# Attention edges: sums of weighted rows by one scan over eight columns-first tiles

## The diff under test

Eight rows are weighted at a time, and the product is laid out by columns: for each of the 256 columns a carry and eight values. One scan of 2304 elements (state x factor + value) sums a part; the factor of a column's carry position is zero, so that the scan starts again there. ScalarE writes the factors, spread over all columns, into PSUM, and copies the sums back into rows. A part's last sums are copied to the next part's carries. There are three part buffers in SBUF and one for the factors. A superblock is stored in two halves of 16 rows, and GpSimd's wait for VectorE is gone.

```diff
-    NQ, B, W = SBT // 4, 3, SBT + 1
+    PT, B, W = 8, 3, SBT + 1
+    NP = SBT // PT
...
-        wv = [pb(c, f"wv{k}_{n}", [P, 4, D]) for k in range(2)]
-        same = sb(c, f"same_g{n}", [P, SBT])
-        acc = sb(c, f"acc_g{n}", [P, D])
+        wt = [sb(c, f"wt{k}_{n}", [P, D, PT + 1]) for k in range(3)]
+        factor = pb(c, f"factor_{n}", [P, D, PT + 1])
...
-                    for k in range(1, NQ + 1):
-                        eng.wait_ge(s_sum.sem, s_sum.at(s, k))
+                    for k in range(2):
+                        eng.wait_ge(s_back.sem, s_back.at(s, 2 * k + 2))
                         eng.nop(nofuse=True)
-                        eng.dma_start(out_v[s * NQ + (k - 1), :, :, :], gb[:, p, 4 * k - 4:4 * k, :]).then_inc(s_st[p].sem, 16)
+                        half = slice(k * SBT // 2, (k + 1) * SBT // 2)
+                        eng.dma_start(out_v[s * 2 + k, :, :, :], gb[:, p, half, :]).then_inc(s_st[p].sem, 16)
...
-                    eng.wait_ge(s_sum.sem, s_sum.at(s, 1, back=2))
...
+                    def factors(k):
+                        eng.wait_ge(s_scan.sem, s_scan.at(s, k))
+                        y = q.samep[:, bass.ds(s * SBT + PT * k, PT)]
+                        eng.activation(factor[:, :, 1:], bc(y, 1, [P, D, PT]), ACT.Copy).then_inc(s_fac.sem, 1)
...
+                    factors(0)
                     eng.wait_ge(s_den.sem, s_den.at(s))
                     for k, y in enumerate((dn, mm_)):
                         ins = eng.activation(gb[:, p, :, D + k * H:D + (k + 1) * H], y[:, :, 1:].rearrange("p h t -> p t h"), ACT.Copy)
                     ins.then_inc(s_seg.sem, 1)
+                    for k in range(NP):
+                        eng.wait_ge(s_scan.sem, s_scan.at(s, k + 1))
+                        if k + 1 < NP:
+                            factors(k + 1)
+                        eng.activation(gb[:, p, PT * k:PT * k + PT, 0:D], wt[(NP * p + k) % 3][:, :, 1:].rearrange("p c t -> p t c"),
+                                       ACT.Copy).then_inc(s_back.sem, 1)
...
-                    k_acc = own(eng.tensor_tensor(acc[:, :].rearrange("p (h c) -> p h c", c=C),
-                                                  gb[:, (p - 1) % B, SBT - 1, 0:D].rearrange("p (h c) -> p h c", c=C),
-                                                  ww[:, :, 0:1].to_broadcast([P, H, C]), ALU.mult))
+                    part = lambda k: wt[(NP * p + k) % 3]
+                    heads = lambda y: y.rearrange("p (h c) -> p h c", c=C)
 
                     def weighted(k):
-                        f = rows[:, 4 * k:4 * k + 4, 0:D].rearrange("p t (h c) -> p t h c", c=C)
-                        w = ww[:, :, 1 + 4 * k:5 + 4 * k].rearrange("p h t -> p t h")
-                        return eng.tensor_tensor(wv[k % 2][:, :, :].rearrange("p t (h c) -> p t h c", c=C), f, bc(w, 3, [P, 4, H, C]), ALU.mult)
-
-                    k_w = own(weighted(0))
-                    after(k_acc)
+                        f = rows[:, PT * k:PT * k + PT, 0:D].rearrange("p t (h c) -> p h c t", c=C)
+                        o = part(k)[:, :, 1:].rearrange("p (h c) t -> p h c t", c=C)
+                        return own(eng.tensor_tensor(o, f, bc(ww[:, :, 1 + PT * k:1 + PT * k + PT], 2, [P, H, C, PT]), ALU.mult))
+
+                    k_in = own(eng.tensor_tensor(heads(part(0)[:, :, 0]), heads(part(-1)[:, :, PT]), ww[:, :, 0:1].to_broadcast([P, H, C]), ALU.mult))
+                    eng.wait_ge(s_back.sem, s_back.at(s, 2, back=1))
+                    k_w = [weighted(0)]
+                    after(k_in)
                     k_dn = own(eng.tensor_tensor(ww[:, :, 0:1], ww[:, :, 0:1], dn[:, :, SBT:W], ALU.mult))
                     after(k_dn)
                     eng.tensor_tensor_scan(flat(dn), mul_m, flat(ww), 0.0, ALU.mult, ALU.add).then_inc(s_den.sem, 1)
-                    k_row = k_same
-                    for t in range(SBT):
-                        k, j = divmod(t, 4)
-                        behind = acc[:, :] if t == 0 else rows[:, t - 1, 0:D]
-                        after(max(k_row, k_w))
-                        ins = eng.scalar_tensor_tensor(rows[:, t, 0:D], behind, same[:, t:t + 1], wv[k % 2][:, j, :], ALU.mult, ALU.add)
-                        if t == SBT - 1:
-                            ins.then_inc(s_sum.sem, 2)
-                        else:
-                            k_row = own(ins)
-                        if j == 0 and k == 0:
-                            k_w = own(weighted(1))
-                        elif j == 0 and k + 1 < NQ:
-                            weighted(k + 1).then_inc(s_sum.sem, 1)
-
-                eng.sem_inc(s_sum.sem, s_sum.base)
-                eng.memset(gb[:, B - 1, SBT - 1, 0:D], 0.0)
+                    eng.wait_ge(s_back.sem, s_back.at(s, 3, back=1))
+                    k_w.append(weighted(1))
+                    for k in range(NP):
+                        after(max(k_in, k_w[k]))
+                        eng.wait_ge(s_fac.sem, s_fac.at(s, k + 1))
+                        eng.tensor_tensor_scan(flat(part(k)), flat(factor), flat(part(k)), 0.0, ALU.mult, ALU.add).then_inc(s_scan.sem, 1)
+                        if k + 1 < NP:
+                            eng.wait_ge(s_scan.sem, s_scan.at(s, k + 1))
+                            k_in = own(eng.tensor_copy(part(k + 1)[:, :, 0], part(k)[:, :, PT]))
+                        if k + 2 < NP:
+                            eng.wait_ge(s_back.sem, s_back.at(s, k) if k else s_back.at(s, NP, back=1))
+                            k_w.append(weighted(k + 2))
```

More of the change, by code:

```diff
@@ L1698, in gat_edges @@
         s_seg = Signal(q.sem(nm("seg")), ahead=1)
-        s_sum = Signal(q.sem(nm("sum")), per=NQ, ahead=2)
-        s_st = [Signal(q.sem(nm(f"st{p}")), per=NQ, inc=16, ahead=1) for p in range(B)]
+        s_fac = Signal(q.sem(nm("fac")), per=NP)
+        s_scan = Signal(q.sem(nm("scan")), per=NP, ahead=1)
+        s_back = Signal(q.sem(nm("back")), per=NP, ahead=1)
+        s_st = [Signal(q.sem(nm(f"st{p}")), per=2, inc=16, ahead=1) for p in range(B)]
+        s_zero = q.sem(nm("zero"))
         s_dv = q.sem(nm("dv"))
-        out_v = q.sums1.rearrange("(p x j) c -> x p j c", p=P, j=4)
+        out_v = q.sums1.rearrange("(p x j) c -> x p j c", p=P, j=SBT // 2)
         flat = lambda y: y[:, :, :].rearrange("p h t -> p (h t)")
@@ L1768, in body @@
                     ins.then_inc(s_seg.sem, 1)
+                    for k in range(NP):
[4 more added lines that the diff above has]
+                                       ACT.Copy).then_inc(s_back.sem, 1)
                 eng.sem_inc(s_seg.sem, s_seg.base)
+                eng.sem_inc(s_back.sem, s_back.base)
+                eng.wait_ge(s_zero, 2)
                 with eng.Fori(0, SB // B) as i:
@@ L1792, in body @@
                     add_m, back_m, mul_m = (y[:, bass.ds(s * (H * W), H * W)] for y in (q.seg_add, q.seg_back, q.seg_mul))
-                    eng.wait_ge(s_sum.sem, s_sum.at(s, 0))
+                    eng.wait_ge(s_scan.sem, s_scan.at(s, 0))
                     eng.nop(nofuse=True)
                     eng.sem_clear(s_dv)
-                    k_same = own(eng.tensor_copy(same[:, :], q.samep[:, here]))
                     eng.wait_ge(s_seg.sem, s_seg.at(s, back=1))
@@ L1824, in body @@
                     eng.tensor_tensor_scan(flat(dn), mul_m, flat(ww), 0.0, ALU.mult, ALU.add).then_inc(s_den.sem, 1)
-                    k_row = k_same
-                    for t in range(SBT):
-                        k, j = divmod(t, 4)
-                        behind = acc[:, :] if t == 0 else rows[:, t - 1, 0:D]
-                        after(max(k_row, k_w))
-                        ins = eng.scalar_tensor_tensor(rows[:, t, 0:D], behind, same[:, t:t + 1], wv[k % 2][:, j, :], ALU.mult, ALU.add)
-                        if t == SBT - 1:
-                            ins.then_inc(s_sum.sem, 2)
-                        else:
-                            k_row = own(ins)
-                        if j == 0 and k == 0:
-                            k_w = own(weighted(1))
-                        elif j == 0 and k + 1 < NQ:
-                            weighted(k + 1).then_inc(s_sum.sem, 1)
-                eng.sem_inc(s_sum.sem, s_sum.base)
-                eng.memset(gb[:, B - 1, SBT - 1, 0:D], 0.0)
+                    eng.wait_ge(s_back.sem, s_back.at(s, 3, back=1))
[10 more added lines that the diff above has]
+                            k_w.append(weighted(k + 2))
+                eng.sem_inc(s_scan.sem, s_scan.base)
+                eng.memset(wt[2][:, :, PT:], 0.0).then_inc(s_zero, 1)
+                eng.memset(factor[:, :, 0:1], 0.0).then_inc(s_zero, 1)
+                eng.wait_ge(s_zero, 2)
                 eng.memset(dn[:, :, :], 0.0)
```

## The computation

```python
def gat_layer(h, src, dst, W, al, ar, b):
    feat = (h @ W).reshape(n, H, F)              # H = 4 heads, F = 64
    ...
    e = leaky_relu(el[src] + er[dst], 0.2)
    m = segment_max(e, dst, num_segments=n)
    ex = exp(e - m[dst])
    denom = segment_sum(ex, dst, num_segments=n)
    msg = feat[src] * (ex / denom[dst])[:, :, None]
    out = segment_sum(msg, dst, num_segments=n)
    return elu(out + b).reshape(n, H * F)
```

## The kernel as it stood

| | |
|---|---|
| time | 7303.72 us median of 3 (7301.52 to 7306.94) |
| profiled execution | 7306.25 us, span 7304.5 us |
| GpSimd gathers, L1751 | 3136 of 0.952 us, 2984.9 us busy; 957.6 us idle before them |
| VectorE row sums, L1830 | 3038 of 0.479 us, 1456.4 us |
| VectorE products, L1818 | 784 of 1.221 us, 957.6 us |
| VectorE idle before L1800 | 1117.8 us, ended by gathers |
| VectorE, 128 elements with plain strides, L1802 | 0.292 us |
| ScalarE in 6000 to 6400 us | 8.73 us busy of 400 |
| DMA in 6000 to 6400 us | share 0.68, 215 GB/s |

### Its profile

The page is one execution under the profiler, slowest core; times in us unless marked ns, Lnnn a source line. Parts: engine busy times, 40 slices in busy tenths (PEclk is TensorE's granted clock), DMA queues, the critical chain, the costliest instruction groups (busy, mean ns, idle before and its releaser), DMA issues. The chain is left out here.

```text
span 7304.5 us, 61625 instructions
## 1 busy us (share of the span) xinstructions
PE 2313.2 (32%) x10543; PEld 1556.2 (21%) x10543; DVE 5456.1 (75%) x9460; ACT 2206.5 (30%) x5437; POOL 5286.7 (72%) x5338
## 2 busy tenths in 40 slices
PE   4688888888887672000000000025000000000000
PEld 4455555555554562000000000024000000000000
DVE  7799999999999575676766666653576666667676
ACT  2688888888887441000000000011000000000001
POOL 4677777777776636777777777757777777777766
PEclk8899999999999886555555555567555555555555
DMA  7666666666666576666667666644566667666667
GB/s 230 190 204 204 204 203 204 204 204 204 204 202 185 145 173 173 218 214 213 219 209 224 208 220 212 215 128 93 185 216 211 221 209 222 210 217 213 214 203 222
DMA packets 820724, 1469.64 MB, mean 201 GB/s; under 512 B 215367, under 2 KB 550602, under 8 KB 820136
## 3 DMA queue, kind: packets, MB, share of 16 engines
q0 software_dynamic: 250912, 673.13, 34.7%
q1 hardware_dynamic: 569736, 795.66, 32.0%
HBM read 754.97 MB, written 713.36 MB: 201 GB/s over the span
## 5 line engine op out<-in xcount | busy, mean ns | idle before, releaser
L1751 POOL DMA_INDIRECT gb_g<-table,ix_g x3136 | 2984.9, 952 | 957.6 <-issue 953.4
L660 POOL DMA_INDIRECT gb<-table,ix x1568 | 1620.7, 1034 | 496.4 <-issue 472.4
L1830 DVE SCALAR_TENSOR_TENSOR gb_g<-gb_g,same_g,wv 128x256 f32<-128x256 f32 x3038 | 1456.4, 479 | 93.9
L1045 PE MATMUL pm<-ident,tl 128*4 128x128 f32 x2 | 0.7, 374 | 4055.5 <-DMA tl<-sums 4055.5
L1764 ACT ACTIVATE ww<-ee 128x132 f32<-128x132 f32 x98 | 27.8, 284 | 3659.8 <-DVE ee L1808 3659.8
L1818 DVE TENSOR_TENSOR wv<-gb_g,ww 128x1024 f32<-128x1024 f32 x784 | 957.6, 1221 | 0.0
L691 PE MATMUL po<-msg,sel 128*128 128x256 f32 x3144 | 861.3, 421 | 144.7 <-DVE msg L803 139.6
L1800 DVE TENSOR_TENSOR ee<-gb_g,held 128x128 f32<-128x128 f32 x98 | 37.3, 381 | 1117.8 <-DMA gb_g<-table,ix_g 1117.8
L1045 PEld LDWEIGHTS pm<-ident,tl 128*4 128x4 f32 x2 | 0.2, 81 | 4056.3 <-DMA tl<-sums 4056.3
L691 PEld LDWEIGHTS po<-msg,sel 128*128 128x128 f32 x3144 | 616.0, 206 | 381.2 <-DVE msg L803 238.0
L683 PE MATMUL pt<-m,r 64*128 64x256 f32 x3136 | 462.9, 413 | 226.1 <-DVE msg L844 222.3
(11 more groups left out here) (281 smaller groups left out, 4377.0 us busy)
## 6 DMA issues: line engine op xcount, KB each, us to landing
sums<-gb_g SPq DMA_DIRECT2D x784, 528.0 KB, 3.5
sums<-ost SPq DMA_DIRECT2D x393, 512.0 KB, 3.2
gb_g<-table,ix_g POOLq DMA_INDIRECT x3136, 3.1
gb<-table,ix POOLq DMA_INDIRECT x1568
table<-f SPq DMA_DIRECT2D x48, 520.0 KB, 6.6
x<-in_x SPq DMA_DIRECT2D x50, 256.0 KB, 3.8
at<-in_rbf SPq DMA_DIRECT2D x100, 128.0 KB
hT_d<-hT SPq DMA_DIRECT2D x49, 256.0 KB, 3.3
```

What stands on the lines that cost most here:

```text
L660: eng.indirect_dma_start(out=gb[:, g, j, :, :].rearrange("p a c -> p (a c)"), out_offset=None, in_=q.table0[:, :], in_offset=bass.Indirect ...
L1751: eng.indirect_dma_start(out=gb[:, p, j, 0:FR], out_offset=None, in_=q.table1[:, :], in_offset=bass.IndirectOffsetOnAxis(ap=ix[:, p, j:j + ...
L1830: ins = eng.scalar_tensor_tensor(rows[:, t, 0:D], behind, same[:, t:t + 1], wv[k % 2][:, j, :], ALU.mult, ALU.add)
```

## Timing with the edit

New time over old: 1.0446, so slower.

The changed kernel takes 7628.3 us (median, 7624.85 to 7636.37) against 7303.61 us before: ratio 1.0446, 95% interval 1.0434 to 1.0457, so 4.5% slower. The prediction was 7332 us with a range of 7312 to 7500.

The account below looks back on a forecast made before the run. The prediction took GpSimd's gathers to bound the attention loops at 40 us per superblock, hiding VectorE's 35 us. Only the two layers' ends added time, 14 us each, 28 us in all, giving 7332 us, range 7312 to 7500.

Parts of the forecast that it names:

- Four products of 2048 elements take 9.2 us at the rate of the old ones: VectorE's work in a superblock: the four new products were priced at the old products' rate, 9.2 us in all.
- a product of 3.7 us and a chain of 41 to 42 us: Product's read with a whole-row stride: if each element pays as in the 128-element operation, VectorE becomes the limit.
- The less likely case: Attention loops: each element of the product pays for the strided read, VectorE becomes the limit, 100 to 200 us more.
- the prediction's own sum: VectorE's chain per superblock: 2.9 us left, scans 20, products 9.2, carry copies 0.8, factor wait about 2.1; sum 35 us.
- carry copies: VectorE's chain in a superblock: two copies of carries beside the products, 0.8 us together.
- The last scan's wait for factors: Last gap in VectorE's superblock: it waits for ScalarE's factors, about 2.1 us, from 1.02 us for 1024 elements.
- the gathers bounded the loop: Attention stages: GpSimd issues a gather every 1.25 us, so the loop takes 49 x 40 us per layer.
- The scan was priced at 5.0 us: VectorE's scan of 2304 elements: about 5.0 us, from 3.46 us for 1568; four take 20 us.
- Each layer's end: Each layer's last superblock, on the path: VectorE 7 us later, copy back 2.1, store some 5 more; 14 us, twice.
- the larger store: End of each layer: a store of 16 rows in place of 4, some 5 us more.
- had the scan cost half its price: VectorE's long scan at half its measured price per element: chain 25 us, time about 7304 us, so not slower.

## Looking back

### Why the prediction was wrong

**The main cause.** The new product walks 2048 elements with a long step, across eight rows of 1056 bytes, and takes 3.80 us where a product that reads along its rows takes 2.27. Four of them make a superblock 6.1 us longer. With the waits for ScalarE this lifted VectorE's chain to 42.8 us, over the 40.06 us in which GpSimd issues the 32 gathers, so VectorE became the limit of both attention loops. With the product's read alone laid along the rows, its size, count and writes kept, the kernel took 7326.5 us instead of 7628.3 and VectorE waited for gathers again. That kernel forms other products, so it shows the cause and is no cure: with the right products read along the rows and the long step put on the write, the product took 3.78 us and the kernel 7587.2.

**The step that failed: "Four products of 2048 elements take 9.2 us at the rate of the old ones".** They took 15.2 us (4 x 3.80), and so the gathers no longer hid VectorE's work. The old products read and wrote along the rows; the new ones do not, and the rate did not carry over. The row for it was there: the profile before had one VectorE operation that read across the rows, 0.381 us for 128 elements against 0.292 for one with plain steps, 0.7 ns more for each element; for 2048 elements this gives 1.4 us more, and measured were 1.5 (3.80 - 2.27). The prediction worked out this very case, a product of 3.7 us and a chain of 41 to 42 us, but set it aside for the old rate and gave no reason.

The Trainium skill, "SBUF — State Buffer", section "Door 1: The DMA port swizzle (why `[64,N]` ≈ `[32,N]`)", states that SBUF has 16-byte cachelines and that each access which crosses to a new line pays a penalty, so that four fp32 values can be stepped over for free. The product at 3.80 us with steps of 1056 bytes agrees; an add of 1.03 us, shown at the end of this document, pays far less for its steps, and there the measurement decides. No run here tells lines apart from other effects of the step.

**The less likely case was also priced too low, at "100 to 200 us more".** The loops lost 285 us (153.7 and 131.4). Four products of 3.7 us in place of 2.3 make a chain of 40.6 us by the prediction's own sum, not 41 to 42, and its sum left out what counts only once VectorE sets the pace. ScalarE does its work in order, so the next exponential stands behind the last copy back, which took 3.84 us and not 2.1 because it reads with a step of 36 bytes; VectorE's wait there grew from 0.35 to 1.5 us. Another 0.4 us between one superblock's last scan and the next one's start had lain in VectorE's idle time. And 16 loads of ScalarE's exponential table, 1.283 us each, moved into the path in layer 1. Besides, three carry copies of 0.42 us run in a superblock, where the sum had two. The last scan's wait for factors was in the sum, at 2.1 us, and measured 1.7. With the copy back reading along the memory the time was 7505.7 us, with factors spread only once 7471.0, and with both 7344.1, the product still at 3.80 us.

So there is no single charge of 325 us: chain and gathers stood 2.7 us apart, and either 6.1 us less in the products or 2.8 us less in the waits brought a superblock back to 40.0 us (with the waits cut, VectorE's own chain was then 40.0 us long; with the products shortened, the gathers set the pace). That is why each of the two changes alone seems to explain nearly the whole loss.

**What was right.** Before, the gathers bounded the loop: all 98 superblocks began after a wait for a gather. The scan was priced at 5.0 us and took 4.95. With the read along the rows the chain from the last landing to the last scan was 34.7 us; the forecast sum was 35. That kernel's 7326.5 us lie 6 us from the 7332 forecast for this case. Each layer's end was to cost 14 us more: 7 for VectorE's longer chain and 7 for the copy back and the larger store. With the read along the rows it cost 13.0 and 12.6 us, in layer 2 6.7 for the chain and 5.9 for copy and store. Inside that last term is some luck: the copy took 3.8 us and not 2.1, so the larger store added about 2 us and not the forecast 5. In the changed kernel the ends cost 20.6 and 20.2 us, because the chain of the last superblock takes 42.3 us there.

**Two sums that come out otherwise.** At the old products' rate, 1.22 us for 1024 elements, four products of 2048 take 9.8 us and not 9.2; the products read along the rows took 9.1. And had the scan cost half its price, the forecast's own terms for copy back and store would give about 7312 us, not 7304.

**Ruled out by the trace alone: gathers or stores held back.** The stores are four times as large and took 7.8 us to land instead of 3.5, and GpSimd waited 155 us in all for buffers. But VectorE waited for a gather only twice after the change, once at the start of each layer, so those waits are a result of the slower loop and not its cause.

### What to carry to other kernels

A rate taken from a row holds only for the row's access pattern: when a change turns a layout, price both sides of every instruction that touches it, here read, write and copy back, from the row with the nearest step, however small that row is. Before work is moved under a bound of another engine, sum the chain with its waits for in-order helpers, and compare the slack that is left (here 40.06 - 35 = 5 us) with the error of the largest term. Replacing 32 short dependent instructions by four long ones saved nothing: four scans and four products took 35.0 us of VectorE (4 x 4.95 + 4 x 3.80) where the old rows and products took 25.1.

### What the runs showed of the hardware

- VectorE pays for a long step on either side. Reading with steps of 1056 bytes the product took 3.80 us, writing with steps of 36 bytes 3.78, and reading along the rows with writes in runs of eight 2.27: about 0.75 ns more for each element.
- ScalarE pays too: its copy of 2048 elements took 3.84 us with steps of 36 bytes on the read and 1.90 us without, about double.
- Not every long step costs that. In the output stage before the change an add that reads its second operand with steps of 256 bytes, three to a run, took 1.031 us for 768 elements, beside 0.945 for a product of 768 with plain runs (groups by line and form, VectorE, kernel before):

```profile
L835 DVE TENSOR_TENSOR tmp<-gb,pt 128x768 f32<-128x768 f32 x392 | 370.5, 945 | 0.0
...
L1593 DVE TENSOR_TENSOR v<-v,x 128x768 f32<-128x768 f32 x24 | 24.8, 1031 | 0.0
```

That is 0.1 ns more for each element, and a rule by which every crossing pays in full would not give it; why it is so cheap stays open. The two rows are an add and a product, so the pair is near and not exact. In a scan a short step cost next to nothing: 1568 elements with a step of 16 bytes on one operand took 3.464 us, and 1567 without it 3.410.
